# Two expert layers: rows gathered through a slot table, results added in memory, and attention's preparation moved into the first layer's return

## The edit

choose additionally builds a slot table on the chip: for each place, the node that stands there (and, in layer 1, its probability), by one-hot products that sum into one bank. Unused places point at 128 zero rows behind the nodes. gate_scores stores the normalized rows to m_h_dram as they are made, in place of the copy in SBUF and the zero fill. The expert stages gather their rows from m_h_dram by the slot table, one indirect transfer for each 128 places, and the scatter is gone. In layer 1 x is first copied to m_back_dram; each result tile is multiplied by its probabilities and added to those rows in memory by an indirect transfer that adds, one after the other; then m_back_dram is copied to the output, and gather_back does not run. In layer 0 gather_back stays and also takes up the load of the projection's weights, the store of x_away and the tables of attention (the steps not shown are the same operations as before, one or two for each node tile). The clearing of the accumulator goes to Pool, in the projection's block.

```diff
-        moe(nc, t, s, Moe("m0", E0, H0, 1, 128))
-        recycle(nc)
-        attention(nc, t, s)
+        with ExitStack() as c:
+
+            tab = lambda name, shape: c.enter_context(nc.sbuf_tensor("an_" + name, shape, F32))
+            s.penalty, s.diffs = tab("pen", [128, STEPS * G]), tab("diffs", [128, 385])
+            s.pass_tab, s.seq_tab = tab("ptab", [1, NG, 2, ROWS]), tab("stab", [1, NG, 2, ROWS + 1])
+            moe(nc, t, s, Moe("m0", E0, H0, 1, 128))
+            recycle(nc)
+            attention(nc, t, s)
         moe(nc, t, s, Moe("m1", E1, H1, 2, 256), out)
...
-        m.x_dram = nc.dram_tensor(f"{m.name}_x_dram", (rows + SPARE * m.top * NT, D), F32, kind="Internal").ap()
-        m.y_dram = nc.dram_tensor(f"{m.name}_y_dram", (rows + SPARE * m.top * NT, D), F32, kind="Internal").ap()
+        m.slot_node = sb("slotnode", [128, m.tiles * m.sub], I32)
+        m.slot_prob = sb("slotprob", [128, m.tiles * m.sub])
+        m.h_dram = nc.dram_tensor(f"{m.name}_h_dram", (N + 128, D), F32, kind="Internal").ap()
+        m.back_dram = nc.dram_tensor(f"{m.name}_back_dram", (N + 128 if m.wide else rows + SPARE * NT, D), F32,
+                                     kind="Internal").ap()
...
-        gather_back(nc, s, m, out)
+            gather_back(nc, t, s, m)
...
-            for a, b in cuts:
-                sp.dma_start(flat[:, a:b], s.zero[:, 0:b - a]).then_inc(zeroed, 16)
-            spare = m.y_dram[m.tiles * m.rows:, :].rearrange("x f -> (x f)").rearrange("(p y) -> p y", p=128)
-            sp.dma_start(spare, s.zero[:, 0:2 * SPARE * m.top * NT]).then_inc(zeroed, 16)
-            sp.wait_ge(zeroed, 16 * (len(cuts) + 1))
+            sp.dma_start(m.h_dram[N:, :], s.zero[:, 0:D]).then_inc(placed, 16)
+            placings = 1
+            if m.wide:
+                sp.dma_start(m.back_dram[N:, :], s.zero[:, 0:D]).then_inc(placed, 16)
+                rows = m.back_dram[0:N, :].rearrange("(n p) f -> p n f", p=P)
+                for n in range(0, NT, GT):
+                    for a, b in split_rows():
+                        sp.dma_start(rows[a:b, n:n + GT], s.x[a:b, n * D:(n + GT) * D]
+                                     .rearrange("p (n f) -> p n f", f=D)).then_inc(placed, 16)
+                placings += 1 + 2 * NT // GT
+            else:
...
+            def stores(q, k, loop):
+                sp.wait_ge(h_in, done(q, RING))
+                for a, b in split_rows():
+                    sp.dma_start(m.h_dram[ds(q * P + a, b - a), :], h_slot[a:b, k, :]).then_inc(stored[k], 16)
...
-                dve.wait_ge(h_kept, free(q))
+                dve.wait_ge(stored[k], (loop + 1) * 32)
                 normalized(nc, s, h_slot[:, k, :], q).then_inc(h_in, 1)
...
+        TS, V, GN = m.tiles * m.sub, m.top, 5
+        pieces = [(k, n) for k in range(m.top) for n in range(0, NT, GN)]
...
-            link(v.tensor_copy(m.place[0:P, :, :], place_f[:, :, :]))
+            v.tensor_copy(m.place[0:P, :, :], place_f[:, :, :])
+
+            link(v.tensor_scalar(high[:, :, :], place_f[:, :, :], 1.0 / 128, 0.5 / 128 - 0.5, ALU.mult, ALU.add))
+            link(v.tensor_scalar_add(high[:, :, :], high[:, :, :], ROUND))
+            link(v.tensor_scalar_add(high[:, :, :], high[:, :, :], -ROUND))
+            v.scalar_tensor_tensor(out=low[:, :, :], in0=high[:, :, :], scalar=-128.0, in1=place_f[:, :, :],
+                                   op0=ALU.mult, op1=ALU.add).then_inc(split_ok, 1)
+            for k in range(m.top):
+                ins = v.tensor_copy(vals[:, k, :, 0], node_no[:, :])
+                if m.top == 2:
+                    ins = v.tensor_copy(vals[:, k, :, 1], m.prob[:, k, :])
+            link(ins)
+            for i, (k, n0) in enumerate(pieces):
+                if i >= SLOTS:
+                    dve.wait_ge(put, i - SLOTS + 1)
+                for n in range(GN):
+                    ins = v.scalar_tensor_tensor(out=of_slot[:, i % SLOTS, n, :, :],
+                                                 in0=s.col[0:P, 0:TS].unsqueeze(1).broadcast_to([P, V, TS]),
+                                                 scalar=high[:, k, n0 + n:n0 + n + 1],
+                                                 in1=vals[:, k, n0 + n, :].to_broadcast([P, V, TS]),
+                                                 op0=ALU.is_equal, op1=ALU.mult)
+                ins.then_inc(slots_ok, 1)
...
+            dve.wait_ge(put, len(pieces))
+            link(v.tensor_scalar(none[:, :], s.bank[4][:, 0:TS], 0.0, unused[:, 0:1], ALU.is_equal, ALU.mult))
+            if m.top == 2:
+                v.tensor_copy(m.slot_prob[:, :], s.bank[4][:, TS:2 * TS])
+            link(v.scalar_tensor_tensor(out=m.slot_node[:, :], in0=s.bank[4][:, 0:TS], scalar=-1.0, in1=none[:, :],
+                                        op0=ALU.add, op1=ALU.add))
...
+            act.wait_ge(split_ok, 1)
+            for i, (k, n0) in enumerate(pieces):
+                if i >= SLOTS:
+                    act.wait_ge(place_ok, i - SLOTS + 1)
+                for n in range(GN):
+                    ins = nc.scalar.activation(apart[:, i % SLOTS, n, :], s.col[0:P, :], ACT.Abs,
+                                               bias=low[:, k, n0 + n:n0 + n + 1], scale=-1.0)
+                ins.then_inc(apart_ok, 1)
+                act.wait_ge(apart_ok, i + 1)
+                if i >= SLOTS:
+                    act.wait_ge(put, i - SLOTS + 1)
+                nc.scalar.activation(place_hot[:, i % SLOTS, :, :], apart[:, i % SLOTS, :, :], ACT.Relu, bias=1.0, scale=-1.0
+                                     ).then_inc(place_ok, 1)
...
+            for i, (k, n0) in enumerate(pieces):
+                pe.wait_ge(place_ok, i + 1)
+                pe.wait_ge(slots_ok, i + 1)
+                for n in range(GN):
+                    last = nc.tensor.matmul(s.bank[4][:, 0:V * TS], place_hot[:, i % SLOTS, n, :],
+                                            of_slot[:, i % SLOTS, n, :, :].rearrange("p v t -> p (v t)"),
+                                            start=(i == 0 and n == 0), stop=(i == len(pieces) - 1 and n == GN - 1))
+                last.then_inc(put, 1)
...
-            def row_loads(i, half):
-                sp.dma_start(x_in[:, half * PAIR:(half + 1) * PAIR, :], x_tiles[:, ds(i * PAIR, PAIR), :]
-                             ).then_inc(x_ok[half], 16)
-
             for q in range(m.ring):
                 loads(q, q)
-            sp.wait_ge(sent, 16 * NT * m.top)
-            for i in range(m.ring // PAIR):
-                row_loads(i, i)
             with sp.Fori(1, T // m.ring) as j:
-                for i in range(m.ring // PAIR):
-                    for k in range(i * PAIR, (i + 1) * PAIR):
-                        loads(j * m.ring + k, k)
-                    row_loads(j * (m.ring // PAIR) + i, i)
+                for k in range(m.ring):
+                    loads(j * m.ring + k, k)
 
         @block.gpsimd
         def _(pool):
 
-            for n in range(NT):
-                for k in range(m.top):
-                    pool.indirect_dma_start(m.x_dram, bass.IndirectOffsetOnAxis(m.place[:, k, n:n + 1], 0),
-                                            s.h_mem[:, n * D:(n + 1) * D], None).then_inc(sent, 16)
+            for q in range(T):
+                if q >= m.ring:
+                    pool.wait_ge(turned, done(q - m.ring))
+                pool.indirect_dma_start(x_in[:, q % m.ring, :], None, m.h_dram,
+                                        bass.IndirectOffsetOnAxis(m.slot_node[:, q:q + 1], 0)
+                                        ).then_inc(x_ok[q % m.ring], 16)
...
+            def gathers(q):
+                if q >= RING:
+                    pool.wait_ge(turned, done(q - RING, RING))
+                for i in range(SUB):
+                    pool.indirect_dma_start(x_in[:, q % RING, i, :], None, m.h_dram,
+                                            bass.IndirectOffsetOnAxis(m.slot_node[:, q * SUB + i:q * SUB + i + 1], 0)
+                                            ).then_inc(x_ok[q % RING], 16)
+
+            def returns(q):
+                pool.wait_ge(y_ok, done(q, RING))
+                for i in range(SUB):
+
+                    if q + i > 0:
+                        pool.wait_ge(stored, (q * SUB + i) * 16)
+                    if i == 0 and q > 0:
+                        pool.sem_inc(returned, 1)
+                    pool.indirect_dma_start(m.back_dram,
+                                            bass.IndirectOffsetOnAxis(m.slot_node[:, q * SUB + i:q * SUB + i + 1], 0),
+                                            y[:, q % SLOTS, i, :], None, compute_op=ALU.add
+                                            ).then_inc(stored, 16)
+
+            for q in range(T + RING + 2):
+                if q < T:
+                    gathers(q)
+                if q >= RING + 2:
+                    returns(q - RING - 2)
...
+            sp.wait_ge(stored, T * SUB * 16)
+            for n in range(0, N, P * GT):
```

(140 more changed lines are left out.)

151 lines of the change are left out of this document (74 added, 77 removed).

## What the kernel has to compute

```python
x = x + gnn0(layernorm(x), edge_weight, W1, b1, W2, b2, src, dst)

# layer 0: E=32, hidden 64, one expert
h = layernorm(x)
e = argmax(h @ router_w.T + router_b)
x = x + relu(relu(h @ W1[e] + b1[e]) @ W2[e] + b2[e])

# attention, 8 heads of 32
h = layernorm(x)
q, k, v = h @ Wq.T, h @ Wk.T, h @ Wv.T
a = softmax_over_edges_of(dst)(k[src] . q[dst] * sqrt(32) + edge_attr)
x = x + segment_sum(v[src] * a, dst) @ Wo.T

# layer 1: E=8, hidden 1024, two experts
h = layernorm(x)
score, e = top_k(h @ Wg.T + bg, 2)
p = softmax(score)
x = x + sum_k p[k] * (relu(h @ W1[e[k]].T + b1[e[k]]) @ W2[e[k]].T + b2[e[k]])
```

## Where the time went without the edit

| what | us |
|---|---|
| median of the timed runs | 2317.33 |
| the profiled execution | 2312.74 |
| its span | 2311.0 |
| layer 0: first scatter issued, first turn of a gathered row, first return gather | 755.4, 791.3, 897.7 |
| attention: weights for the projection issued, first product, first step's gather issued | 933.5, 938.3, 1023.9 |
| attention: first turn of an edge tile; last gather issued | 1040.1, 1648.1 |
| layer 1: first scatter, last scatter, first expert product | 1775.5, 1838.0, 1851.3 |
| layer 1: one expert tile (from one store to the next, 1908.72 to 1920.68) | 11.96 |
| layer 1: last result ready, first return gather, last return gather | 2232.9, 2241.3, 2303.4 |
| DMA while layer 1's experts run | some 7 tenths busy, 225 to 232 GB/s |

### Profiler output for the unedited kernel

One profiled execution on the slowest core, in us unless ns is written; L12 is line 12 of the kernel. 1 busy time (PEld: TensorE's weight loads), 2 busy tenths in 40 slices (PEclk: granted clock), 3 DMA queues, 4 the chain that ended last, 5 costly groups with the idle time before them and its releaser, 6 DMA issues. The chain is left out here.

```text
span 2311.0 us, 38680 instructions
## 1 busy us (share of the span) xinstructions
PE 1757.9 (76%) x9408; PEld 1328.1 (57%) x9408; DVE 1388.5 (60%) x2811; ACT 923.1 (40%) x2696; POOL 1112.8 (48%) x1168
## 2 busy tenths in 40 slices
PE   5299994777675384668999999999974099999970
PEld 3154442333364252336777777777754099999970
DVE  6265331223385144357888888888763088888853
ACT  0200000000021020127777777777521089999950
POOL 5776777777071403027777777777403600000016
PEclk9999997888895695788999999999985599999995
DMA  9995433332212594337777777777432376666635
GB/s 372 401 252 108 115 84 82 91 82 69 50 42 88 156 269 123 125 96 209 200 200 201 200 200 202 200 200 200 114 132 102 125 265 232 225 225 232 228 106 150
DMA packets 174246, 390.16 MB, mean 169 GB/s; under 512 B 64951, under 2 KB 117704, under 8 KB 157503
## 3 DMA queue, kind: packets, MB, share of 16 engines
q1 hardware_dynamic: 88722, 180.05, 22.7%
q0 software_dynamic: 57824, 142.00, 21.8%
q10 hardware_dynamic: 27554, 66.40, 10.9%
HBM read 285.28 MB, written 103.06 MB: 168 GB/s over the span
## 5 line engine op out<-in xcount | busy, mean ns | idle before, releaser
L347 POOL DMA_INDIRECT adj_dram<-ga_row,ga_to x416 | 398.6, 958 | 153.7 <-issue 118.9
L627 PE MATMUL bank<-ga_adj,h 125*128 125x512 f32 (+1 forms) x700 | 293.9, 570 | 97.2 <-issue 96.8
L517 DVE TENSOR_TENSOR sideT<-sideT,bank 128x512 f32<-128x512 f32 (+1 forms) x196 | 119.0, 619 | 283.6 <-PE bank L627 283.6
L627 PEld LDWEIGHTS bank<-ga_adj,h 125*128 125x128 f32 x700 | 131.3, 198 | 250.8 <-issue 250.3
L1750 PE MATMUL bank<-af_wv,af_hot 128*125 128x264 f32 x928 | 255.1, 397 | 21.1 <-issue 15.5
L1479 POOL DMA_INDIRECT m1b_back<-m_y_dram,m_place x50 | 48.1, 963 | 417.3 <-PEq L1466 402.3
L766 ACT ACTIVATE gc_low<-gc_emb 125x512 f32<-125x512 f32 x25 | 15.8, 631 | 553.9 <-DVE gc_emb L701 553.9
L1324 PE MATMUL bank<-m1e_xT,m1e_w 128*128 128x256 f32 x1536 | 230.6, 287 | 6.8 <-DVE m1e_xT L1437 6.1
L1343 PE MATMUL bank<-m1e_w,m1e_hid 128*128 128x256 f32 x1536 | 224.8, 283 | 0.0
L1716 POOL DMA_INDIRECT x<-kv_dram,step_src x180 | 188.6, 1048 | 54.9 <-issue 53.9
L1324 PEld LDWEIGHTS bank<-m1e_xT,m1e_w 128*128 128x128 f32 x1536 | 204.3, 194 | 8.0 <-DVE m1e_xT L1437 6.5
(11 more groups left out here) (353 smaller groups left out, 3542.7 us busy)
## 6 DMA issues: line engine op xcount, KB each, us to landing
adj_dram<-zero SPq DMA_DIRECT2D x25, 1562.5 KB, 17.0
ga_adj<-adj_dram ACTq DMA_DIRECT2D x25, 1367.2 KB
m1e_w2raw<-in_m_w SPq DMA_DIRECT2D x32, 1028.0 KB, 7.2
h<-in_m_w SPq DMA_DIRECT2D x32, 1024.0 KB, 5.4
m_x_dram<-zero SPq DMA_DIRECT2D x9, 1562.5 KB, 12.8
m0e_w<-in_m_w SPq DMA_DIRECT2D x56, 192.5 KB, 3.3
h<-m_x_dram SPq DMA_DIRECT2D x32, 256.0 KB, 6.9
m_y_dram<-zero ACTq DMA_DIRECT2D x32, 256.0 KB, 2.3
```

What stands on the lines that cost most here:

```text
L347: pool.indirect_dma_start(s.adj_dram, bass.IndirectOffsetOnAxis(to[:, b:b + 1], 0), total[:, b:b + 1], None).then_inc(landed[k], 16)
L517: v.tensor_tensor(here, here, bank, ALU.add).then_inc(added, 1)
L627: last = nc.tensor.matmul(s.bank[u % BANKS][:, 0:b - a], stat, adj[0:rows, j % SLOTS_A, a:b], start=(j == lo), stop=(j == hi - 1))
```

## Measured

The kernel now needs 2.3% more time.

The changed kernel takes 2374.61 us (median of 4 runs, 2372.43 to 2377.83), against 2321.59 us for the kernel before in the same comparison: 1.0232 times as long, 95% interval 1.0196 to 1.0268. The ratio leaves out one run of the kernel before, of 2358.41 us, which was over 1.5% longer than its fastest.

The account below looks back on a forecast made before the run. The prediction took the expert loop to stay bound by TensorE at 12 us for a tile. Its terms, -38 -17 +10 -15 -6 -46 = -112 us, gave 2206 us, range 2175 to 2255.

Parts of the forecast that it names:

- this loop stays TensorE's: Layer 1's expert loop: TensorE keeps setting the pace, 12 us for a tile; VectorE has room for two products more.
- the price of an adding scatter: End of layer 1: two serial adding scatters take about 10 us; a plain scatter lands in 2.4 us.
- the way to a slower kernel: Layer 1's loop: 64 adding scatters strictly serial, 8 us each, make it 512 us instead of 383, kernel 2335; slower 0.06.
- Layer 0's dispatch without the scatter: Before layer 0's experts: 25 scatters go, a slot table comes first; the experts start 17 us earlier.
- Layer 1's: Before layer 1's experts: 50 scatters go, a slot table comes first; the experts start 38 us earlier.
- both gates: Gates of both layers: storing features to memory, and layer 1's copy of x queued first, cost 10 us more.
- The slot tables: Before the experts: activations at 394 ns and wider ones cost about 26 us in layer 1, 13 us in layer 0.
- The attention's tables: Attention: tables hid behind the issue of gathers, so only the stretched gather comes back: 6 us, not 16.
- The projection: Projection: with weights and x_away moved into the first return, it loses waits of 4 and 10.8 us: 15 us less.
- The tail: End of layer 1: 77 us of gathers, sums and store give way to scalings, adding scatters and a copy: 46 us less.
- two scalings and two scatters: New tail of layer 1: two scalings, then two serial adding scatters, the scatters taking about 10 us.
- the copy: New tail of layer 1: one copy of 3.2 MB in memory, about 19 us with its landing.

## Looking back

### Why the prediction was wrong

The main cause: layer 1's expert loop became bound by its return. The change adds each tile's results to memory with two indirect scatters, each of which waits for the one before it to land. The prediction said that this loop stays TensorE's at 12 us for a tile; it took 16.1, and the loop 497.1 us instead of 386.7. With plain stores and the old return gathers in layer 1 alone the loop took 384.5 us and the kernel 2304.4 us instead of 2374.6. With the same adding scatters, but the two of a tile sent to two tables so that neither waits for the other, the loop took 384.8 us and the kernel 2251.1 us (without joining the two tables). The failed step is the price of an adding scatter. It was put at some 5 us from a plain scatter that lands in 2.4 us outside the loop. At the quiet end of the kernel that price holds: there an adding scatter landed 3.7 to 3.9 us after its issue began. In the loop the first of a pair landed after 3.8 us and was followed by its partner after 4.1; the partner landed after 11.2 us, and the next tile's first scatter followed after 12.0. The prediction did name this as the way to a slower kernel, at 8 us each, which is the 16 us measured for a pair, but held it for unlikely.

What made the second scatter of a pair long is seen only in part. Pool frees a result buffer just before the first scatter, and VectorE starts its pent-up work. The second scatter's issue, 1.55 us at the quiet end, lasted 5.64 us and ended at 1984.65, 0.14 us after VectorE's stretch of work (1984.51); after it the transfer still had to land beside the weight loads that this work set off. The Trainium skill, page "SBUF — State Buffer", section "SBUF: two separate sides", says that Pool cannot write the descriptors of a transfer while VectorE runs an operation in a mode that takes the port pair that they share. The trace agrees in where the second issue ended, but not for the first scatter: its issue (1974.90 to 1976.53) lay in the same stretch of work and took 1.63 us. So whether that rule is the reason for the 5.64 us is not shown. With VectorE released one scatter later, after the first had landed, the second issue took 1.59 us, the first scatter took 9.0 us to land beside the weights in place of 3.8, the loop took 462.6 us, and the kernel 2332.7 us. That is 34.5 us back of the loop's 110.4; the rest stayed with the order of the two. Both scatters at once into one table were not tried. The Trainium skill, page "DMA: Bandwidth & Descriptors", section "Rules for kernel authors", says that an adding transfer reads its destination and writes it later, so that another write in between is lost; no run here shows such a loss, but it is why the order exists.

The second cause was not in the prediction at all: the time of layer 0's expert loop. It ran 152.1 us instead of 106.4, at a granted clock of 0.50 (1.2 GHz) throughout, where the kernel before had 0.87 on average in its profile. TensorE was busy 147.75 of 152 us. Six extra products before the loop brought the clock to 0.99 in it, the loop to 84.5 us, and the kernel to 2311.1 us; with TensorE idle for 27 us ahead of the loop in place of 6 it took 151.4 us. The Trainium skill, page "TensorE: Matmul & The Clock Gate", section "What's actually happening", says that the default is the throttled clock and that activity releases it. Here a loop that kept TensorE busy 97% of the time did not release it, so the measurement decides. What of the change tips it is only partly settled: holding TensorE until six tiles of rows had landed, so that the loop starts without the gaps of 1.0 and 0.2 us, brought the clock back in eight of eleven runs. The first rows now come one gather at a time, 1.26 us apart, and not in loads of two tiles.

This second loss is not the change's alone. The kernel before took 2354 to 2359 us, at a mean clock of 0.853 or 0.854, in seven of its 19 runs of the last comparison; no trace shows such a run, but its profiled time of 2312.7 us plus the 45.7 us of this loop is 2358 us. Without that loop the stages of the changed kernel sum to 14.8 us more than before. So at an equal clock in layer 0's loop the change costs some 15 us, an estimate from these differences, and layer 1's loop alone outweighs all that the other steps won.

The other terms, one by one:

- Layer 0's dispatch without the scatter was to start the loop 17 us earlier; sorting and dispatch fell by 21.7 us. Layer 1's was to start 38 us earlier, against 10 us more for both gates: its sorting and dispatch fell by 39.2 us, its gate grew by 10.0, and layer 0's did not grow. The slot tables were reckoned at 13 and 26 us; the first gather or scatter came 11.1 and 24.3 us later after the sorting began than before. Near in size, and right in kind.
- The attention's tables were to give 6 us and not 16, as only the gather stretched by VectorE's clearing lay on Pool's chain; the stage fell by 5.8 us. Right.
- The projection was to give 15 us, and the stretch from the return's start to the attention grew by 6.4 us. The projection's own run fell from 85.7 to 76.4 us, as its key and value stores no longer wait behind x_away. But the cost came back before it. The return's block now ends only when the last piece of x_away has landed (VectorE waited 8.7 us at its end, against 1.9), its gathers and sums took 6 us more beside the stores, and the clearing of the accumulator, now Pool's, held two small operations of VectorE for 5 us. The step that failed is that moved work costs nothing where it is put.
- The tail was to fall from 77 to 31 us, and fell from 73.0 to 29.0. The fall is right, its terms are not. The 77 us began one result too early, at 2233.5 us; the last was ready at 2237.97. Of the new tail, two scalings and two scatters were put at some 12 us and the copy at 19. Pool had four scatters left at its start, 16.5 us in all up to 2358.87 us, and the copy took 12.5. The two errors cancel, which was luck.

Summed: -112 us were predicted. Add the 110 us of layer 1's loop, the 46 us of layer 0's and the 21 us of the projection, and +65 is reached, against +60.4 between the spans.

### What to carry to other kernels

A return that adds in memory trades a tail for a chain: price it by the wait from one transfer's start to the next one's, under the loop's own traffic, and compare all that a tile needs with the tile's time, before believing the tail's gain. Where it must be ordered, giving neighbours different destinations took the whole loss away here, before the cost of joining them; releasing VectorE one scatter later took a third of it. And when a stage's start is moved or thinned, look at TensorE's granted clock there: a loop that keeps 2.4 GHz may still be unable to reach it, and a few large products ahead of it were worth 64 us here.

### What the runs showed of the hardware

- An adding scatter of 128 rows of 1 KB took Pool 1.55 us to issue in the quiet tail against 0.96 for a plain one. In the loop the first of a pair took 1.63 us in most tiles and its partner 4.6 to 6.1. It landed 3.7 to 11.5 us after its issue began (median 4.0): 3.7 to 4.0 for nearly every first one, 9.4 to 11.5 for nearly every partner beside the weight loads. The view of this line in the changed kernel:

```profile
L1357 POOL DMA_INDIRECT m_back_dram<-zero,m_slotnode x64: 1549/1686/6105, 1873.6 to 2355.0; - x64
...
DMA to landing us min/median/max: 3.7/4.0/11.5
```

- Small operations of VectorE can be held by Pool in turn: while Pool cleared 125x6600 elements in 5.60 us, one operation on 125x25 elements took 5.13 us and ended 0.03 us after the clear; its like took 0.18 before the change. Three others that began within 0.3 us of the clear's start took 0.20 us each.

```profile
969.15 5.60 POOL L1695 MEMSET at_acc<- 125x6600 f32 x1 [15.99 <-POOLq L91]
...
969.65 5.13 DVE L172 TENSOR_SCALAR mean<-mean 125x25 f32<-125x25 f32 x1
```

- The granted clock of one and the same loop took different courses: 84.5 us at 0.99 behind the burst, and 151 to 152 us at 0.50 with TensorE busy 97%. In the kernel before, it rose at about 795 us, some 4 us into the loop, fell at about 874 us, 2 us after a wait of 1.46 us for rows, and did not rise again in that loop.
